# GpSimd's scatters between its other operations, and ScalarE's second copy of the rows

**Trace summary.** The page is one execution under the profiler, slowest core; times in us unless marked ns, Lnnn a source line. Parts: engine busy times, 40 slices in busy tenths (PEclk is TensorE's granted clock), DMA queues, the critical chain, the costliest instruction groups (busy, mean ns, idle before and its releaser), DMA issues. The chain is left out here.

```text
span 1080.7 us, 19369 instructions
## 1 busy us (share of the span) xinstructions
PE 940.1 (87%) x5725; PEld 360.1 (33%) x5725; DVE 901.7 (83%) x1891; ACT 812.2 (75%) x1549; POOL 744.5 (69%) x1212
## 2 busy tenths in 40 slices
PE   4699898998989999899998999889798998699970
PEld 2112222222222222222222222222135775477640
DVE  5797999999999999999999999999756677355766
ACT  2127898898888998898988989888676787477640
POOL 4853152877878778787887877766647677777771
PEclk9999999999999999999999999999789999899995
DMA  9859767856667566785667757531333454354556
GB/s 217 138 139 226 146 205 134 158 149 117 176 131 157 150 123 181 131 154 144 130 180 133 150 138 131 161 95 53 90 99 97 146 165 150 122 159 141 182 167 247
DMA packets 367832, 159.68 MB, mean 148 GB/s; under 512 B 289248, under 2 KB 332144, under 8 KB 364016
## 3 DMA queue, kind: packets, MB, share of 16 engines
q1 hardware_dynamic: 347376, 122.06, 50.4%
q0 software_dynamic: 11136, 19.61, 5.5%
q10 hardware_dynamic: 9216, 16.78, 4.7%
HBM read 87.85 MB, written 71.82 MB: 148 GB/s over the span
## 5 line engine op out<-in xcount | busy, mean ns | idle before, releaser
L1294 DVE TENSOR_REDUCE neg_max<-bank 128x1 f32<-128x512 f32 x1024 | 642.7, 681 | 43.2 <-PE bank L2071 38.7
L1845 ACT ACTIVATE probs<-bank 128x512 f32<-128x512 f32 x1024 | 543.1, 605 | 74.6 <-PE bank L2083 71.1
L2071 PE MATMUL bank<-Kt,Qt 48*128 48x512 bf16 x1024 | 333.3, 396 | 41.4 <-DVE neg_max L1294 32.5
L2083 PE MATMUL bank<-Qt,Kt 51*128 51x512 bf16 x1024 | 325.7, 390 | 7.5 <-ACT probs L1845 4.9
L2096 PE MATMUL bank<-probs,Vt 128*16 128x512 f32 x2048 | 274.1, 608 | 0.0
L2071 PEld LDWEIGHTS bank<-Kt,Qt 48*128 48x128 bf16 x1024 | 72.4, 94 | 367.7 <-DVE neg_max L1294 322.9
L1185 POOL DMA_INDIRECT y_dram<-y_rows,row_in x156 | 153.8, 986 | 56.6 <-issue 43.7
L1101 POOL DMA_INDIRECT rows_dram<-rows,slot x128 | 129.6, 1013 | 49.1 <-issue 33.5
L1974 ACT ACTIVATE probs<-bank,w3b_cur 128x512 f32<-128x512 f32 x78 | 53.6, 688 | 56.9 <-PE bank L2121 56.9
L1728 DVE SCALAR_TENSOR_TENSOR probs<-bank,w3b_cur,probs 128x512 f32<-128x512 f32 x78 | 58.3, 749 | 39.0 <-ACT probs L1974 39.0
L2083 PEld LDWEIGHTS bank<-Qt,Kt 51*128 51x128 bf16 x1024 | 72.4, 93 | 37.3 <-ACT probs L1845 29.9
(11 more groups left out here) (254 smaller groups left out, 1246.8 us busy)
## 6 DMA issues: line engine op xcount, KB each, us to landing
o_dram<-o_sb ACTq DMA_DIRECT2D x64, 256.0 KB, 3.2
row_in<-rows_dram SPq DMA_DIRECT2D x39, 260.0 KB, 2.7
Qt<-q_dram SPq DMA_DIRECT2D x64, 128.0 KB
Kt<-k_dram SPq DMA_DIRECT2D x64, 128.0 KB
y_in<-y_dram SPq DMA_DIRECT2D x16, 512.0 KB, 4.6
q_dram<-q_parts SPq DMA_DIRECT2D x48, 128.0 KB, 4.9
k_dram<-k_parts SPq DMA_DIRECT2D x48, 128.0 KB, 5.7
rows_dram<-rows SPq DMA_DIRECT2D x4, 1040.0 KB, 5.5
```

Of the source, the lines that this page charges most:

```text
L1294: dve.tensor_reduce(neg_max[:, side, a, col:col + 1], score_a[m % 3][:], AX_X, ALU.max, negate=True).then_inc(s_max, 1)
L1845: act.activation(probs[:, 4 * (j % 2) + (k ^ 1)], score_b[n % 3][:], ACT.Exp).then_inc(s_exp, 1)
L2071: pe.matmul(score_a[m % 3][:], Qt[b % BUFS][first:first + ROWS, n, P * c:P * c + P], Kt[b % BUFS][first:first + ROWS, n], start=True, stop ...
L2083: pe.matmul(score_b[m % 3][:], Kt[b % BUFS][first:first + ROWS + PARTS, n, P * c:P * c + P], Qt[b % BUFS][first:first + ROWS + PARTS, n], ...
```

**Old kernel.**

| what | value |
|---|---|
| measured time, median of 3 | 1082.86 us (1082.09 to 1085.71) |
| the profiled execution | 1082.42 us, span 1080.7 us |
| busy over the span | PE 940.1, DVE 901.7, ACT 812.2, POOL 744.5 us |
| window 376.7 to 421.9 us, about one stage | of 45.20 us: PE 41.94, DVE 43.28, ACT 40.35, POOL 36.94 us busy |
| GpSimd's scatters L1101, whole span | 128, mean 1013 ns, 49.1 us idle before them |

**Computes.**

```python
mod = (_silu(c) @ wmod).reshape(16, 6, 1, -1)
sa, ca, ga, sb, cb, gb = (mod[:, i] for i in range(6))   # ga, gb: kept at least 0.25 from zero
h = _layernorm(x) * (1 + ca) + sa
x = x + ga * attn(h, Wq, Wk, Wv)     # 16 heads, softmax, + h, then a norm over (tokens, features)
h = _layernorm(x) * (1 + cb) + sb
# ffn: the two largest of 8 gate logits, their softmax as weights, for each chosen expert
#      (silu(h @ w1 + b1) * (h @ w2 + b2)) @ w3 + b3
x = x + gb * ffn(h, w1, b1, w2, b2, w3, b3, gate_w)
```

**Patch.** At the head of a stage GpSimd issued the four second-choice scatters of batch b-4 in a row, then scaled and shifted the rows of batch b-3 and wrote them twice. Now one tensor operation stands between every two scatters. For that, the two normalising operations on x of batch b+3 come from the end of the stage to its head, and the rows' scaling is parted from their shift. The last of the four first-choice scatters of batch b-3 moves from the end of stage b to behind relay_v of stage b+1. GpSimd writes the rows once; the second copy is made by ScalarE ahead of the exponentials of quad 12.

```diff
--- before.py
+++ after.py
@@ -982,7 +982,7 @@
                 pool.tensor_tensor(slot_f[:].unsqueeze(3), sums[1][:, :, :, 0:1], sums[1][:, :, :, 1:2], ALU.add)\
                     .then_inc(s_slot_f, 1)
 
-            def x_rows(b):
+            def x_scale(b):
 
                 at = slice(TT * b, TT * b + TT)
                 pool.wait_ge(s_x_in, (b + 1) * DMA)
@@ -990,6 +990,10 @@
                 pool.wait_ge(s_misc_full, misc_index("x_turn", b - 1) + 1)
                 pool.tensor_tensor(x_norm[:], x_in[:], x_rstd[:, at].unsqueeze(2).broadcast_to([P, TT, D]), ALU.mult)\
                     .then_inc(s_x_scaled, 1)
+
+            def x_move(b):
+
+                at = slice(TT * b, TT * b + TT)
                 pool.wait_ge(s_x_scaled, b - 2)
                 pool.tensor_tensor(x_norm[:], x_norm[:], x_shift[:, at].unsqueeze(2).broadcast_to([P, TT, D]), ALU.add)\
                     .then_inc(s_x_norm, TT)
@@ -1029,22 +1033,24 @@
                 pool.wait_ge(s_f_ve, f + 1)
                 pool.tensor_tensor(f_rstd[:], f_ve[:], neg_half[:, 0:TT], ALU.pow).then_inc(s_f_rstd, 1)
 
-            def front_rows(f):
+            def front_scale(f):
 
                 par = f % 2
                 pool.wait_ge(s_f_norm, TT * (f + 1))
                 pool.wait_ge(s_mod_all[par], (f // 2 + 1) * DMA)
                 pool.tensor_tensor(f_scaled[:], f_norm[:], mod_all[:, par, 1].unsqueeze(1).broadcast_to([P, TT, D]),
                                    ALU.mult).then_inc(s_f_scaled, 1)
+
+            def front_rows(f):
+
+                par = f % 2
                 pool.wait_ge(s_f_scaled, f + 1)
                 if f >= 2:
                     pool.wait_ge(s_scattered[par], 2 * TT * (f // 2) * DMA)
                 else:
                     pool.wait_ge(s_idle_filled, IDLE * BLK // (IDLE_STEP * P) * DMA)
-                for k in range(2):
-                    pool.tensor_tensor(rows[:, par, k, :, 0:D], f_scaled[:],
-                                       mod_all[:, par, 0].unsqueeze(1).broadcast_to([P, TT, D]), ALU.add)\
-                        .then_inc(s_h_row, 1)
+                pool.tensor_tensor(rows[:, par, 0, :, 0:D], f_scaled[:],
+                                   mod_all[:, par, 0].unsqueeze(1).broadcast_to([P, TT, D]), ALU.add).then_inc(s_h_row, 1)
                 tokens(f)
 
             def tokens(f):
@@ -1095,9 +1101,9 @@
                 pool.wait_ge(s_h_row, 2 * (f + 1))
                 pool.wait_ge(s_token, 2 * (f + 1))
 
-            def scatter(f, k):
-
-                for t in range(TT):
+            def scatter(f, k, tiles=range(TT)):
+
+                for t in tiles:
                     pool.indirect_dma_start(rows_dram, bass.IndirectOffsetOnAxis(ap=slot[:, k, t:t + 1], axis=0),
                                             rows[:, f % 2, k, t], None).then_inc(s_scattered[f % 2], DMA)
 
@@ -1106,13 +1112,27 @@
                     split_max(b - 1, 1)
                 if has(b, 0, NB - 1):
                     relay_v(b, par)
+                if has(b, 4, NB):
+                    scatter(b - 4, 0, range(3, 4))
                 if has(b, 3, NB):
                     f_sums(b - 3)
                     front_power(b - 3)
                 if has(b, 1, NB):
                     max_move(b - 1, 1)
                 if has(b, 4, NB):
-                    scatter(b - 4, 1)
+                    scatter(b - 4, 1, range(0, 1))
+                if has(b, 1, NB - 4):
+                    x_scale(b + 3)
+                if has(b, 4, NB):
+                    scatter(b - 4, 1, range(1, 2))
+                if has(b, 1, NB - 4):
+                    x_move(b + 3)
+                if has(b, 4, NB):
+                    scatter(b - 4, 1, range(2, 3))
+                if has(b, 3, NB):
+                    front_scale(b - 3)
+                if has(b, 4, NB):
+                    scatter(b - 4, 1, range(3, 4))
                 if has(b, 3, NB):
                     front_rows(b - 3)
                 if has(b, 2, NB + 1):
@@ -1127,7 +1147,8 @@
                     if b < 3:
                         max_move(b, 0)
                 if b == 0:
-                    x_rows(3)
+                    x_scale(3)
+                    x_move(3)
                 if b == 1:
                     idle_rows(2)
                 if b == 2:
@@ -1150,15 +1171,13 @@
                     y_power(b - 2)
                 if has(b, 2, NB - 1):
                     y_move(b - 2)
-                if has(b, 1, NB - 4):
-                    x_rows(b + 3)
                 if b == NB:
                     y_normal(b - 2)
                 if has(b, 3, NB):
                     places(b - 3)
                     second_score(b - 3)
                     front_slots(b - 3)
-                    scatter(b - 3, 0)
+                    scatter(b - 3, 0, range(3) if b < NB else range(TT))
 
             x_power(0, 1)
             pool.wait_ge(s_x_rstd, 1)
@@ -1835,6 +1854,11 @@
                 act.wait_ge(s_misc_read, misc_index("mean", b) + 1)
                 act.activation(z[:], y[:], ACT.Square, bias=y_mean[:], accum_out=y_sq[:]).then_inc(s_y_sq, 1)
 
+            def row_copy(f):
+
+                act.wait_ge(s_h_row, 2 * f + 1)
+                act.activation(rows[:, f % 2, 1, :, 0:D], rows[:, f % 2, 0, :, 0:D], ACT.Copy).then_inc(s_h_row, 1)
+
             def exps(b, j, halfway):
 
                 if j >= 2 or later(b):
@@ -1897,6 +1921,8 @@
                         y_sum_all(b - 2)
                     if r == 10 and has(b, 2, NB - 1):
                         y_squares(b - 2)
+                    if r == 12 and has(b, 3, NB):
+                        row_copy(b - 3)
                     done = r - 1 + QUADS - LAG
                     if 1 <= r <= LAG + 1 and done % 4 == 0 and has(b, 1, NB):
                         o_store(b - 1, done // 4 - 1)
@@ -1933,11 +1959,6 @@
                 }
                 if n in steps:
                     steps[n]()
-
-            def row_copy(f):
-
-                act.wait_ge(s_h_row, 2 * f + 1)
-                act.activation(rows[:, f % 2, 1, :, 0:D], rows[:, f % 2, 0, :, 0:D], ACT.Copy).then_inc(s_h_row, 1)
 
             def first(n):
                 act.wait_ge(s_ht, n + 1)
```

**Effect.** The edit cost 1.7% of the run time.

The changed kernel takes 1100.5 us (median of 8 runs, 1098.92 to 1102.96) against 1082.02 us for the kernel before (8 runs). The ratio is 1.0168, with a 95% interval of 1.0153 to 1.0182: slower by 1.7%, about 18.5 us. The profiled execution has a span of 1101.6 us.

The account below looks back on a forecast made before the run. VectorE was busiest, 43.3 of each 45.2 us stage, with GpSimd's queue deciding part of the rest. Stages 4 to 12 add 8.7 to 9.6 us, stage 13 returns about 0.9: net about +7, 1090 us (1080 to 1097).

Parts of the forecast that it names:

- the forecast's own sum: Stages 4 to 12: 2.2 - 1.26 = +0.97 us each, perhaps 0.1 us more; +8.7 to 9.6 us, net about +7 us.
- The copy takes 1.26 us out of GpSimd's queue: Ahead of the split of the row maxima: the second copy's 1.26 us go to ScalarE, which has idle time.
- The x_norm operations add 2.2 us to that queue: Ahead of the split: two operations of 1.04 us, about 2.2 us with gaps; less the copy, +0.97 us a stage.
- The rows come late for TensorE at quad 5: Rows for h_turn come over 2 us later; part of quad 9's wait moves to quad 5, nothing added.
- The scatters' places are worth nothing, or 0.1 us a stage: Stages 4 to 12: each scatter keeps 0.30 us of idle before it; cold starts add perhaps 0.1 us.
- The first and last stages have slack: First and last stages: slack was expected there, with no size given.
- stage 13 gives 0.9 us back: Stage 13 has no x_norm work, so it gives back about 0.9 us.
- The rival: Scatters' 0.30 us idle hidden, four times; quad 9's wait shrinks some 0.2 us a stage; about 1080 us; no separate chance.

**Why the prediction was wrong: right in direction, less than half in size.**

The forecast was 1090 us (1080 to 1097); the kernel took 1100.5 us against 1082.0 us before. It named the right suspect, the two x_norm operations at the stage's head (GpSimd's scaling and shifting of x for the batch three ahead), but only one of their costs.

**Main cause.** Moving GpSimd's two x_norm operations from the end of the stage, where it had 1.66 us to spare, to its head costs 16.0 of the 18.5 us: with them put back and all else left as changed, the kernel takes 1084.5 us. Of the 16.0 us, 4.9 us are lost in the first stages and 11.1 us in stages 4 to 12 (with the operations early from stage 4 on only, it takes 1095.6 us). In the changed kernel the loss of stages 4 to 12 comes in two ways. GpSimd has more to do ahead of its split of the row maxima, for which TensorE waits. And its operations collide with VectorE's f_norm (the normalising of the rows, four in each stage): the second f_norm, 0.34 us before, takes 1.75 us and ends together with GpSimd's x_norm operation. The 56 f_norm cost 33.5 in place of 21.5 us, and GpSimd then stands 0.75 us for them ahead of f_scaled, the scaling of the rows. That the collision alone can lengthen a stage is shown by one such GpSimd operation put into idle time between two scatters: f_norm held to 1.62 us, stages 45.28 to 46.55 us, kernel 1084.5 to 1095.5 us.

Both ways end in one number, when the split ends. Counted from f_ve, the GpSimd operation that opens the norm of the rows, with the median of stages 5 to 12 ("full clock" leaves out the stages in which TensorE's granted clock fell):

| kernel | end of the split | stage | difference |
|---|---|---|---|
| before (GpSimd writes the rows twice) | 23.36 us | 45.18 us | 21.82 us |
| changed, both x_norm operations back at the end | 23.07 us | 45.27 us | 22.20 us |
| the same, one of them between two scatters | 24.34 us | 46.56 us | 22.22 us |
| changed | 24.54 us | 46.74 us | 22.20 us |
| changed, both ahead of all scatters, stages at full clock | 24.53 us | 46.74 us | 22.21 us |
| changed, both behind the rows, stages at full clock | 25.26 us | 47.46 us | 22.20 us |

Wherever the operations stand, a stage is 22.2 us longer than the way to the end of the split. With ScalarE's copy this rest is 0.38 us longer than before, which is the 0.37 us that VectorE waits for scores behind the copy. Only with the copy alone (split at 22.09 us, stage 44.64 us) is VectorE the limit and not the split.

The Trainium skill says on this, in "SBUF — State Buffer", section "SBUF: two separate sides", that VectorE and GpSimd share one pair of ports under an exclusive lock, which the one that starts first holds for its whole instruction, against VectorE operations in a two-port mode or with two SBUF inputs. By that rule, the traces agree: f_norm reads and writes SBUF and is held to the end of GpSimd's operation; the row maxima, which read PSUM, stay at 681 ns in both kernels. By the recorded starts f_norm was first (379.79 us against 380.40 us) and yet it was held, so the recorded starts alone do not give the order. In which mode f_norm runs, no row shows.

The account in parts, each a difference of medians (each part starts where the one above ends, so the sum is no check of them):

| part | us |
|---|---|
| ScalarE makes the second copy | 1077.6 - 1082.3 = -4.7 |
| scatters in their new places | 1084.5 - 1077.6 = +6.9 |
| x_norm operations early in the first stages | 1100.5 - 1095.6 = +4.9 |
| x_norm operations early in stages 4 to 12 | 1095.6 - 1084.5 = +11.1 |
| sum (measured: +18.5) | +18.2 |

Against the forecast's own sum, between the two profiled executions: 4.0 us were lost before stage 3 (forecast: none), 13.5 us in stages 4 to 12 (forecast: 8.7 to 9.6), and 2.9 us in stages 13 to 15 (forecast: 0.9 given back).

**Step by step.**

- *The copy takes 1.26 us out of GpSimd's queue ahead of the split of the row maxima and goes to ScalarE, which has idle time for it.* Right for the queue, but the copy was put at nothing on ScalarE's side, and that failed: it takes 0.64 us there, and VectorE waits 0.37 us for scores behind it, in every stage. Alone the copy took the kernel to 1077.6 us, 0.53 us a stage.
- *The x_norm operations add 2.2 us to that queue, less 1.26 us for the copy, so stages 4 to 12 lose 0.97 us each, 1.07 us at most.* This step failed in size: they lost 1.55 us each. The way to the end of the split grew by 1.18 us, and ScalarE's copy added the 0.37 us. The sum held GpSimd's durations only and had no term for what VectorE does in that stretch: 0.75 us of GpSimd's time went into the wait for the held f_norm, and some 0.4 us were saved ahead of the scatters. A scatter beside f_norm cost VectorE little (0.33 to 0.58 us for each); a tensor operation next in GpSimd's queue held it for 1.4 us.
- *The rows come late for TensorE at quad 5, but that is the same delay and is not added.* This held. With the same two operations ahead of all scatters TensorE's wait for the rows rose from 0.65 to 1.82 us, and a stage still took 46.74 us, as in the changed kernel, wherever the clock stayed at 1.00. With both behind the rows, the wait for the rows was 0.36 us and that for the split 2.70 us, and the stage again followed the split. What made these two kernels slower still, 1108.9 and 1120.9 us, is in part a cost for which the forecast had no term: behind waits of 1.8 and 2.7 us TensorE's granted clock fell to 0.50 to 0.57 in ten of the sixteen stages 5 to 12 of the two, and such a stage took 0.9 to 2.1 us more than one at the full clock.
- *The scatters' places are worth nothing, or 0.1 us a stage.* Failed: they cost 6.9 us. One scatter now stands between the scaling of the rows and their shift. Ahead of the scaling it had filled a wait of 1.28 us for f_norm; behind it, the rows end 11.69 in place of 10.70 us after f_ve, and the split as much later (23.07 in place of 22.09 us).
- *The first and last stages have slack, and stage 13 gives 0.9 us back.* Failed. In stage 1 the early x_norm operation stood 14.64 us in front of the q and k splits, waiting for x_in, whose load is issued behind the experts' weights. TensorE then waited 4.94 us, and its granted clock was 0.51 for 5.4 us behind that. Together this is worth 4.9 us. At the other end, stages 13, 14 and 15 took 45.30, 45.05 and 49.17 us in place of 45.18, 44.00 and 47.41 us. No x_norm operation is there. The copy alone accounts for little of it (44.65, 44.20 and 47.77 us); with the scatters in their new places and the x_norm operations put back it is all there (45.27, 45.04 and 49.15 us). So the loss of the last stages belongs to the scatters' places.
- *The rival: the idle 0.30 us ahead of a scatter vanishes behind a tensor operation.* Half true: it is 0.15 to 0.17 us there, and the scatter itself about as long as in a row (0.97 to 1.02 us). That saves some 0.4 us over the four scatters (0.30, 0.17, 0.16 and 0.16 us ahead of them in place of four times 0.30 us) and does not reach what was lost.

How the 11.1 us of stages 4 to 12 divide between the queue and the collision is an estimate and was not measured alone. Against the kernel with the x_norm operations put back the split ends 1.47 us later in each stage, and 0.75 us of that is GpSimd's wait for the held f_norm, so about half is the collision. No order tried took the collision away without new waits: with both operations ahead of the scatters f_norm was free, but GpSimd waited 0.47 us for TensorE and 0.26 us more ahead of the scatters, and the split ended as late as before.

**What to carry to other kernels.**

An operation moved to another place in an in-order queue has three prices: the deadlines of all that stands behind it there (also the early ones, not only the last), the wait for its own input at that place in the first stages, and what other engines do at that moment. Before a GpSimd tensor operation takes a place where descriptor work stood, look at what VectorE runs there: an SBUF operation of 0.34 us was held for 1.4 us in most stages. Work that stands ahead of a wait can be free, and the same work behind it is not, so fill a wait rather than space the operations evenly. And where a stage repeats, look for the one event whose time plus a constant gives the stage's length; here it was the end of the split.

**What the runs showed of the hardware.**

- A VectorE operation that starts during a scatter, with a GpSimd tensor operation next in the queue, was held until the latter ended, even where it should have been over before: f_norm started at 374.31 us, x_norm is recorded from 374.79 us, and f_norm ended at 375.93 us. The Trainium skill ("Perfetto Trace Analysis", section "GPSIMD Engine Instruction") says that a GpSimd operation begins to run ahead of the start that the profile reports, which is that of its first read; the trace agrees with that, and does not show when the lock is taken.
- A scatter holds f_norm too, but only in its later part. Started 0.52 to 0.56 us into a scatter of about 1.0 us and with no x_norm behind it, f_norm took 0.42 to 0.50 us and ended 0.02 to 0.04 us behind the scatter (372.93 to 373.38 us in the kernel before, the scatter to 373.36 us); started 0.1 us into one it took 0.33 to 0.35 us. The f_norm that were held for 1.1 us and more had mostly started at such a moment, 0.44 to 0.55 us into a scatter, with x_norm next in the queue. That the hold by the scatter passed over into the hold by x_norm is a reading of these rows and is not shown.
- Behind a long wait TensorE's granted clock can fall to its lower level, 1.2 in place of 2.4 GHz, and eight matmuls take 1.91 in place of 1.05 us. This was so behind waits of 1.82 us in four of the stages 5 to 12 and behind 2.70 us in six of them, and not in the others, with the same waits. What decides it within these stages is open. With the wait of 1.82 us VectorE lost 1.93 us (1.70 and 0.23) at the full clock and 3.16 us (1.70 and 1.46) where the clock fell.
